# Self attention values in a decoder layer: one 32-column strip of TensorE for each of four heads, instead of 128-column stationaries into shared PSUM partitions

## The diff under test

The four heads of a unit are taken from groups two apart (0, 2, 4, 6 or 1, 3, 5, 7) instead of four neighbours. Each head's product has a stationary of 32 columns (the 16 of its own group, and 16 of zeros at either the left or the right) and writes its own 32 of the 128 PSUM partitions. The even unit starts each strip, the odd unit adds to it. The number of matmuls and the moving data stay as they are. The scores read their keys with a step of two groups.

```diff
+STRIP = 2 * SD
...
             def scores(u):
 
-                j, g = u // 2, slice(4 * (u % 2), 4 * (u % 2) + 4)
+                j, g = u // 2, slice(u % 2, NG, 2)
                 product3(bank[u % 2][:], [(qT_h[:, j, :], qT_l[:, j, :], kTz_h[:, g, :], kTz_l[:, g, :])])\
                     .then_inc(s_ready, 1)
...
-                j, half = u // 2, u % 2
+                j, odd = u // 2, u % 2
                 for i in range(UH):
-                    g = UH * half + i
-                    done = nc.tensor.matmul(bank[4][:, j * P:(j + 1) * P], vz[:, g * P:(g + 1) * P],
-                                            probsT[:, u % 2, i, :], start=(g == 0), stop=(g == NG - 1))
+                    strip = (2 * i + odd) * P + i * STRIP
+                    done = nc.tensor.matmul(bank[4][i * STRIP:(i + 1) * STRIP, j * P:(j + 1) * P],
+                                            vz[:, strip:strip + STRIP], probsT[:, u % 2, i, :],
+                                            start=(odd == 0), stop=(odd == 1))
                 done.then_inc(av_done, 1)
```

## The program it belongs to

```python
B, T, D_IN, D_OUT = (2, 256, 512, 512)
N_HEADS, N_KV = (32, 8)
HEAD_DIM = D_OUT // N_HEADS          # 16
GROUP_SIZE = N_HEADS // N_KV         # 4
...
k_h = jnp.repeat(k, GROUP_SIZE, axis=1)
v_h = jnp.repeat(v, GROUP_SIZE, axis=1)
scores = jnp.einsum('bhqd,bhkd->bhqk', q, k_h) / math.sqrt(HEAD_DIM)
scores = jnp.where(causal[None, None], jnp.finfo(scores.dtype).min, scores)
attn = jax.nn.softmax(scores, axis=-1)
ctx = jnp.einsum('bhqk,bhkd->bhqd', attn, v_h)
ctx = ctx.transpose(0, 2, 1, 3).reshape(b, t, D_OUT)
return ctx @ Wo
...
x = x + _L0_attn_ref(_layernorm(x, axis=-1), L0_attn_Wq, L0_attn_Wk, L0_attn_Wv, L0_attn_Wo)
x = x + _L0_xattn_ref(_layernorm(x, axis=-1), ctx_4096, ctx_4096, pos_BxS2, mask_BxSxS2_ik0, ...)
x = x + _L0_ffn_ref(_layernorm(x, axis=-1), ...)
```

## Baseline

| what | before |
|---|---|
| time, median of 3 (lowest, highest) | 885.37 us (884.38, 886.26) |
| span of the profiled execution | 883.6 us |
| TensorE matmul busy | 833.9 us (94%) |
| TensorE weight load busy | 684.7 us (77%) |
| VectorE, ScalarE, GpSimd busy | 571.1 us, 432.0 us, 395.8 us |
| line 1321 matmuls (the changed product) | 512 instructions, 68.3 us busy, mean 276 ns as the page counts them |
| line 1321 weight loads | 512 instructions, 65.0 us busy, 191 ns each |

### Profiler output for the unedited kernel

One profiled execution on the slowest core, in us unless ns is written; L12 is line 12 of the kernel. 1 busy time (PEld: TensorE's weight loads), 2 busy tenths in 40 slices (PEclk: granted clock), 3 DMA queues, 4 the chain that ended last, 5 costly groups with the idle time before them and its releaser, 6 DMA issues.

```text
span 883.6 us, 16647 instructions
## 1 busy us (share of the span) xinstructions
PE 833.9 (94%) x4440; PEld 684.7 (77%) x4440; DVE 571.1 (65%) x2002; ACT 432.0 (49%) x1443; POOL 395.8 (45%) x438
## 2 busy tenths in 40 slices
PE   4699999999999999899999999999999999999997
PEld 3487877878787867678888788888788888888773
DVE  5855454645555464777777667677576677677787
ACT  3655556555564577334444434444344444444642
POOL 6643433434443344465445455545355555554200
PEclk9699999999999999999999999999999999999998
DMA  9811101010101101430121211211211211200002
GB/s 313 206 31 42 47 12 59 0 59 0 59 24 36 47 1 49 132 107 29 35 83 37 85 36 36 83 36 30 79 36 36 83 36 46 73 14 7 8 1 95
DMA packets 49344, 49.21 MB, mean 56 GB/s; under 512 B 2672, under 2 KB 37632, under 8 KB 49296
## 3 DMA queue, kind: packets, MB, share of 16 engines
q1 hardware_dynamic: 48784, 47.56, 17.6%
q0 software_dynamic: 512, 1.14, 0.4%
HBM read 38.20 MB, written 10.49 MB: 55 GB/s over the span
## 4 chain that ended last, share of the span: by engine, by line
PE 72%; issue 14%; DVE 6%; POOL 3%; ACT 3%; DMA 0%; POOLq 0%; DVEq 0%; ACTq 0%
PE bank L1199 10%; PE bank L1201 10%; PE bank L1200 10%; PE bank L1482 6%; PE bank L1478 6%; PE bank L1479 6%; PE bank L1418 6%; PE bank L1207 5%; PE bank L1335 3%; POOL probs L400 3%; PE bank L1321 3%; PE bank L1511 2%; PE bank L1509 2%; PE bank L1508 2%; PE bank L1187 1%
## 5 line engine op out<-in xcount | busy, mean ns | idle before, releaser
L400 POOL TENSOR_TENSOR probs<-exps,rsums 128x256 f32<-128x256 f32 x256 | 162.8, 649 | 199.2 <-DVE rsums L826 198.3
L541 ACT ACTIVATE exps<-neg_scores,neg_max 128x128 f32<-128x128 f32 x512 | 199.3, 393 | 12.9 <-DVE neg_max L818 12.9
L1199 PE MATMUL bank<-xn2T_l,wq_h 128*128 128x512 f32 x256 | 106.2, 415 | 1.5 <-DVE X L902 0.8
L736 ACT CAST pT_h<-bank 128x512 fp32r<-128x512 f32 x64 | 37.4, 585 | 137.1 <-PE bank L1207 137.1
L1201 PE MATMUL bank<-xn2T_h,wq_l 128*128 128x512 f32 x256 | 101.2, 395 | 0.0
L1478 PE MATMUL bank<-wo_l,oT_h 128*128 128x512 f32 x256 | 100.6, 393 | 0.3 <-issue 0.3
L1200 PE MATMUL bank<-xn2T_h,wq_h 128*128 128x512 f32 x256 | 100.8, 394 | 0.0
L1479 PE MATMUL bank<-wo_h,oT_h 128*128 128x512 f32 x256 | 99.8, 390 | 0.0
L740 ACT CAST oT_h<-bank 128x512 fp32r<-128x512 f32 x64 | 37.5, 587 | 122.7 <-PE bank L1511 122.7
L541 ACT ACTIVATION_READ_ACCUMULATOR exps<-neg_scores,neg_max 128x1 f32 x512 | 97.2, 190 | 0.0
L474 POOL TENSOR_TENSOR Q<-ra,rb 128x512 f32<-128x512 f32 x64 | 83.9, 1311 | 18.1 <-DVE rb L1014 18.1
(11 more groups left out here) (174 smaller groups left out, 1862.0 us busy)
## 6 DMA issues: line engine op xcount, KB each, us to landing
ring<-in_L_xattn_Wq SPq DMA_DIRECT2D x32, 256.0 KB, 2.8
ring<-in_L_xattn_Wo SPq DMA_DIRECT2D x32, 256.0 KB, 2.6
k_cross<-kxT SPq DMA_DIRECT2D x8, 512.0 KB, 3.2
v_cross<-vx SPq DMA_DIRECT2D x8, 512.0 KB, 2.6
k_g<-k_cross SPq DMA_DIRECT2D x8, 512.0 KB, 4.4
v_in<-v_cross SPq DMA_DIRECT2D x8, 512.0 KB, 5.5
X<-in_x SPq DMA_DIRECT2D x8, 256.0 KB, 7.4
cx<-in_ctx SPq DMA_DIRECT2D x8, 256.0 KB, 2.6
```

Of the source, the lines that this page charges most:

```text
L400: nc.gpsimd.tensor_tensor(probs[:, i, h], exps[:, i, h], rsums[:, i, h].unsqueeze(2).to_broadcast([P, UH // 2, P]), ALU.mult)\
L541: last = nc.scalar.activation(exps[:, i, h, :], neg_scores[:, i, h, :], ACT.Exp, bias=neg_max[:, i, h:h + 1], scale=-1.0, accum_out=sums[: ...
L1199: nc.tensor.matmul(ps, a_h, b_l, start=(first and t == 0), stop=False)
```

## Timing with the edit

The edit saved 1.6% of the run time.

| | before | after |
|---|---|---|
| median time | 884.88 us (883.86 to 886.26, 4 runs) | 870.12 us (869.95 to 872.77, 4 runs) |
| ratio, 95% interval | | 0.9838 (0.9819 to 0.9856) |
| span of the profiled execution | 883.6 us | 869.3 us |

The kernel became 14.8 us faster. Most lies in the self part: from the start of the first changed product to that of the last pass 307.6 us before and 293.8 us after, 13.8 us less of a span that is 14.3 us shorter.

What follows compares the result with a forecast made beforehand. The prediction took TensorE as the limit of the self part. A net 0.3 us a unit, 19 us over 64 units, less a fifth, left 15 us and gave 870 us, range 848 to 890 us.

Steps and rivals of the forecast that it cites:

- the number of steps that a product takes: In a unit's product of eight matmul instructions: five steps instead of eight, 0.56 us, saving 0.33 us a unit.
- the net saving of a unit: TensorE time saved per unit's product after paying for the crossings: 0.3 us, 19 us in all.
- the share of it that arrives: In the self part, a fifth of the 19 us is lost to late probabilities; 15 us remain.
- the strongest rival of the forecast: In the changed product, strips run one after another and each unit pays both tails: 20 us more, 906 us; slower 0.20.
- TensorE was the limit: In the self part TensorE is busy 39.21 of 40 us; VectorE, ScalarE and GpSimd work 15 to 22 us.
- the other possibility: In a unit's product, all four heads side by side: two steps, 0.22 us, saving 0.67 us a unit.
- The tails: At the crossings between full and split array the pipeline may run empty: some 0.16 us each, up to 0.32 us a unit.

## Looking back

### Why the prediction was right, and which of its steps were not

The forecast was 870 us (848 to 890) and the kernel takes 870.12 us, 14.8 us less than before. The mechanism was the forecast one, but three steps were off: the number of steps that a product takes, the net saving of a unit, and the share of it that arrives. The saving was set too low (19 us instead of 22) and the loss too (a fifth instead of a third), and that the two errors cancel to 0.1 us is luck.

**The main cause: strips run at the same time.** A unit's product (four heads' probabilities times their values; 64 units in all) is eight matmul instructions, two for each head. With four heads in four strips their starts are 7 ns apart within each four, and the whole product holds TensorE's stream for 0.36 us instead of 0.81 us. With all four heads sent to one and the same strip, the stationaries as narrow as in the kernel after, it held the stream for 0.99 us and the kernel took 898.29 us in its one timed run, 12.9 us more than before, 10.6 us of it between the first and the last of these products. (That is the strongest rival of the forecast, strips one after another with both crossings paid, for which it had 906 us.) With two strips of two heads each it was 0.57 us and 877 us. Regrouping the heads without the strips left the time at 885.38 us (ratio 1.0004, interval 0.9986 to 1.0022). So the distinct places of the results are the cause, not the shorter weight loads (0.11 us instead of 0.19 us each) and not the strided keys. Whether what matters is the strip of the array or the place in PSUM stays open: in all these runs the instructions that shared a strip also wrote the same PSUM elements, and no run gave them one strip and different columns of the bank. The Trainium skill, page "TensorEngine Tiling (Array Packing)", section Key Properties, says that tiles load and multiply in parallel; the trace agrees, with starts 7 ns apart.

**TensorE was the limit, as forecast.** A row of 39.49 us had 38.66 us of TensorE's work; after the change 35.95 us of work are left, and the row takes 37.53 us.

**The step that failed: five steps of 0.11 us, because the order is kept.** The prediction let the second instruction of one head pair with the first of the next, and so put the product at 0.56 us. With two heads to each of two strips A and B, the order A A B B (both heads of one strip, then both of the other) took 0.57 us and A B A B 0.56 us, both in four pairs of starts. Instructions of one strip start one after another, and other strips go on meanwhile. Hence four heads in four strips need two waves (last start at 0.15 us), which the prediction named as the other possibility and did not take. The Trainium skill, page "TensorE: Matmul & The Clock Gate", section "The mechanism" of Part 3, says that matmuls keep program order in start and end ("strict FIFO, no reordering"). If nothing passed a waiting matmul, A A B B would have taken a step of 0.11 us more than A B A B; its stretch is 0.007 us longer, and for the starts the measurement decides (of the ends the trace shows nothing measured).

**The tails, sized nearly right in sum, and a net saving that did not follow.** A tail is the time that a crossing between full width and strips costs. The prediction read up to 0.16 us for each of the two crossings between full width and strips, 0.32 us in all, from a matmul's length over its step. Measured: 0.09 us going in (0.326 us from the start of the instruction ahead, instead of 0.233) and 0.19 us coming out (0.54 us from the last start to the second instruction behind the product, instead of 0.35), 0.28 us in all. The product's last matmul starts 0.63 us earlier than before, where the prediction had 0.33 us, or 0.67 us for two steps. 0.628 - 0.09 - 0.19 leaves 0.34 us a unit. The 0.89 us that it read for a product before the change are 0.81 us from start to start. The forecast took 0.3 us, which did not follow from its own terms: 0.33 us less the tails would have been next to nothing, 0.67 us less the tails 0.35 us. In sum 22 us for 64 units, not 19. The Trainium skill, page "TensorEngine Tiling (Array Packing)", section Key Properties, says that a change of tiling mode drains TensorE; the gaps of 0.09 and 0.19 us at the two ends agree with it.

**The part that does not arrive, sized too low.** The prediction took off a fifth, for probabilities that come late after short slots. A third went: 22 us of stream gave 14.8 us, and late probabilities are only a part of the reason. The start-to-start times of the changed product within one steady row, in us, show where ("full width" are two runs of the kernel after with the old 128-column product put back in the units named):

| units | before | after | 1, 3, 6 full width | 0, 2, 4 full width |
|---|---|---|---|---|
| 0 to 1 | 5.25 | 4.91 | 4.82 | 5.33 |
| 1 to 2 | 4.88 | 4.90 | 5.00 | 4.79 |
| 2 to 3 | 3.90 | 3.55 | 3.46 | 4.00 |
| 3 to 4 | 5.05 | 5.05 | 5.15 | 4.96 |
| 4 to 5 | 3.59 | 3.25 | 3.25 | 3.69 |
| 5 to 6 | 4.29 | 4.29 | 4.20 | 4.29 |
| 6 to 7 | 3.84 | 3.52 | 3.62 | 3.52 |
| 7 to 0 | 8.68 | 8.05 | 8.05 | 7.96 |
| row | 39.49 | 37.53 | 37.55 | 38.55 |

The saving of units 1, 3 and 5 did not shorten their own stretch at all. Behind unit 1 TensorE comes to the next row's query projection before VectorE has written its low part (0.2 us of waiting in each row); behind units 3 and 5 it comes to the transposes before the probabilities are there. What the transposes wait for began with scores that stand ahead of this product in the program, so a shorter product here only lengthens the wait. Behind unit 5, for instance, the transposes start 0.69 us behind the last scores, and before it was 0.36 us; after the change:

```profile
214.01 0.40 PE L1202 MATMUL bank<-kTz_h,qT_l 128*128 128x512 f32 x1
214.70 0.66 PE L1208 MATMUL bank<-ident,probs 128*128 128x128 f32 x4 [0.29 <-POOL probs L401]
```

Unit 6 lost its saving too, though the stretch behind it is 0.32 us shorter. The scores behind unit 6 are the next row's first, and wait for its keys and queries. The last thing ahead of them is the low part of the queries, on VectorE; they start 0.21 us behind its end, before as after. VectorE comes to it after masking the scores that stand behind unit 5's product, so what unit 5 saved arrives here: from unit 5's product to these scores pass 5.63 us before and 5.31 us after. Unit 6's own saving turned into idle time ahead of them, 0.59 us instead of 0.28 us, here before the change and then after it:

```profile
225.07 0.68 DVE L841 TENSOR_TENSOR qT_l<-bank,qT_h 128x512 fp32r<-128x512 f32 x1
225.96 0.47 PE L1199 MATMUL bank<-kTz_l,qT_h 128*128 128x512 f32 x1 [0.28 <-issue]
```
```profile
217.50 0.68 DVE L842 TENSOR_TENSOR qT_l<-bank,qT_h 128x512 fp32r<-128x512 f32 x1
218.39 0.47 PE L1200 MATMUL bank<-kTz_l,qT_h 128*128 128x512 f32 x1 [0.59 <-issue]
```

So three savings of a row are lost, those of units 1, 3 and 6. With the full-width product put back in just these, 24 of the 64 units, the kernel took 871.39 us, at the ratio of the kernel after (0.9837 against 0.9838). With it put back in units 0, 2 and 4 it took 875.96 us, ratio 0.9916, 7 us more by the ratios (24 x 0.34 = 8.2 us were expected; had each unit counted alike, 5.5 us in either run). So what is saved ahead of the scores on which a later wait depends arrives, and what is saved between those scores and the wait does not. The stretch from unit 7 to unit 0 gave 0.63 us, more than its unit's saving: the step into the output projection, which needs the attention result copied out of PSUM, fell from 0.46 to 0.30 us, and before the change the product of unit 7, which waits for the copy of its own probabilities, held the stream for 0.91 us where others held it for 0.81 us. With the stretches 0 to 1, 2 to 3, 4 to 5 and 6 to 7, 0.32 to 0.35 us shorter each, this makes the 1.96 us of the row.

The run with a single strip has no repeats, but its distance (12.9 us) is far beyond the scatter of the others. What makes the crossings cost 0.09 and 0.19 us was not tried, and no run changed unit 5 or 7 alone.

### What to carry to other kernels

A product whose useful output is narrow can share the array with its neighbours if each writes its own 32 partitions; count waves as the most instructions that fall to one strip (here two, four and eight, with the last start at 0.15, 0.37 and 0.79 us), and add the crossings at both ends (0.28 us together here). Arrange the work so that each of the neighbours has a strip of its own: two heads to a strip gave 8 us, one head to a strip 15 us. Before counting a saving on the limiting engine in full, look for each wait behind it at where the awaited chain begins: a saving ahead of that point arrives, one behind it turns into waiting, even where the trace of before shows no wait of the engine at all (the transposes behind unit 3 here).

### What the runs showed of the hardware

- Going from full width to 32-column strips costs 0.09 us, going back 0.19 us, in the kernel after; the run with a single strip shows the same two (0.326 us ahead, 0.203 + 0.337 us behind).
- The first instructions of different strips start 7 ns apart (13 ns with A A B B). Instructions that share a strip start 0.11 us apart, the same step as for the full width; only the first such step is 0.13 us.
- A weight load of 32 float32 columns takes 0.11 us in the trace, one of 128 columns 0.19 us, and here the shorter one gained nothing by itself.
- A strip's waiting instructions do not hold back another strip's first: two strips with two heads each took 0.568 us in the order A A B B and 0.561 us in A B A B.
- Narrow stationaries that all go to one strip are a loss: 0.99 us for eight instructions, 0.81 us in full width, since the crossings are paid and nothing overlaps; from the instruction ahead to the second behind, 1.65 us against 1.36 us.
